# Attention scores from high and low float32r parts of Q and K instead of whole float32

**Profile.** One profiled execution on the slowest core, in us unless ns is written; L12 is line 12 of the kernel. 1 busy time (PEld: TensorE's weight loads), 2 busy tenths in 40 slices (PEclk: granted clock), 3 DMA queues, 4 the chain that ended last, 5 costly groups with the idle time before them and its releaser, 6 DMA issues.

```text
span 593.2 us, 11721 instructions
## 1 busy us (share of the span) xinstructions
PE 515.7 (87%) x3393; PEld 437.7 (74%) x3393; DVE 362.3 (61%) x1463; ACT 346.7 (58%) x1040; POOL 261.2 (44%) x279
## 2 busy tenths in 40 slices
PE   3666897998998999698998798998798989989991
PEld 2665696887767779566888677888577979878991
DVE  4876958678444755745755656656647584445462
ACT  4142475766555776255785265884356768878620
POOL 2054550177877300477200677100775007767154
PEclk9989899999999999999999899999899999999997
DMA  7922122433411220312121312123112135284143
GB/s 229 318 92 71 51 82 77 114 97 92 129 54 50 68 79 2 112 53 67 51 67 36 92 53 68 37 67 86 49 54 77 33 91 152 85 237 116 45 129 88
DMA packets 76555, 52.66 MB, mean 89 GB/s; under 512 B 5968, under 2 KB 72400, under 8 KB 76496
## 3 DMA queue, kind: packets, MB, share of 16 engines
q1 hardware_dynamic: 68304, 35.14, 20.7%
q0 software_dynamic: 8192, 16.79, 9.5%
HBM read 26.35 MB, written 25.56 MB: 88 GB/s over the span
## 4 chain that ended last, share of the span: by engine, by line
PE 59%; DVE 19%; issue 9%; POOL 5%; ACT 4%; DMA 3%; SPq 0%; POOLq 0%; DVEq 0%; ACTq 0%
PE ps L940 13%; PE ps L803 7%; PE ps L805 6%; PE ps L804 6%; PE ps L984 6%; PE ps L961 5%; PE ps L1008 5%; PE ps L996 3%; PE ps L956 3%; POOL slots L599 3%; POOL gath L612 2%; PE ps L866 2%; DVE xg L1173 2%; DVE x L1243 2%; PE ps L829 2%
## 5 line engine op out<-in xcount | busy, mean ns | idle before, releaser
L612 POOL DMA_INDIRECT gath<-slot_out,slot x128 | 121.9, 952 | 189.8 <-issue 158.8
L599 POOL DMA_INDIRECT slots<-xg,slot x128 | 126.5, 988 | 111.1 <-DVE slot L1227 73.0
L730 ACT ACTIVATE silu<-ps 128x256 f32<-128x256 f32 x248 | 96.0, 387 | 98.8 <-PE ps L805 97.8
L940 PEld LDWEIGHTS ps<-weights_out,hidT 128*128 128x128 f32 x736 | 107.1, 190 | 20.9 <-issue 8.1
L940 PE MATMUL ps<-weights_out,hidT 128*128 x736 | 114.0, 277 | 2.3 <-ACT yb L738 0.8
L1257 DVE TENSOR_TENSOR hid<-silu,ps 128x256 f32<-128x256 f32 x184 | 76.7, 417 | 43.1 <-ACT silu L730 41.9
L803 PE MATMUL ps<-weights,rowsT_hi 128*128 x184 | 89.0, 484 | 11.5 <-DVE rowsT_lo L1042 11.2
L1042 DVE TENSOR_TENSOR rowsT_lo<-ps,rowsT_hi 128x128 fp32r<-128x128 f32 x184 | 53.2, 289 | 68.8 <-ACT rowsT_hi L752 66.9
L750 ACT COPY hidT<-ps 128x256 f32<-128x256 f32 x184 | 68.6, 373 | 24.9 <-PE ps L961 19.0
L961 PE MATMUL ps<-ident,hid 128*128 128x128 f32 x368 | 70.7, 274 | 3.0 <-DVE hid L1257 3.0
L805 PE MATMUL ps<-weights,rowsT_hi 128*128 x184 | 72.7, 395 | 0.0
(11 more groups left out here) (126 smaller groups left out, 926.3 us busy)
## 6 DMA issues: line engine op xcount, KB each, us to landing
xs<-slots SPq DMA_DIRECT2D x40, 256.0 KB
slot_out<-yb SPq DMA_DIRECT2D x8, 768.0 KB, 4.6
slot_out<-yb SPq DMA_DIRECT2D x8, 704.0 KB, 4.6
x<-in_L_attn_x SPq DMA_DIRECT2D x4, 512.0 KB, 6.7
slots<-yb SPq DMA_DIRECT2D x4, 512.0 KB, 6.6
slots<-xg,slot POOLq DMA_INDIRECT x128, 2.2
gath<-slot_out,slot POOLq DMA_INDIRECT x128, 2.5
out<-x SPq DMA_DIRECT2D x8, 256.0 KB, 3.1
```

What stands on the lines that cost most here:

```text
L599: nc.gpsimd.indirect_dma_start(out=slots_d[u % 2][:, :], out_offset=bass.IndirectOffsetOnAxis(ap=slots[u % 3][:, k, t:t + 1], axis=0), in_ ...
L612: nc.gpsimd.indirect_dma_start(out=gath[:, u % 2, t, k, :], out_offset=None, in_=y_d[u % 2][:, :], in_offset=bass.IndirectOffsetOnAxis(ap= ...
L730: nc.scalar.activation(silu[:, i % 2, :], ps[:, MID_BANK + i % 2, 0:F], ACT.Silu).then_inc(silu_done, 1)
L940: last = nc.tensor.matmul(ps_y, hidden_of(g, c), out_weights_of(g, c), start=c == 0, stop=c == FC - 1)
```

**Timings so far.**

| what | value |
|---|---|
| median of 3 runs | 600.08 us (597.47 to 600.49) |
| the profiled execution: its time, its span | 595.06 us, 593.2 us |
| TensorE (PE) matmuls busy | 515.7 us (87%) |
| VectorE (DVE) busy | 362.3 us (61%) |
| ScalarE (ACT) busy | 346.7 us (58%) |
| chain that ended last, shares | PE 59%, DVE 19%, issue 9%, POOL 5%, ACT 4%, DMA 3% |
| of it the score matmuls, line 984 | 6% |

**Computes.**

```python
def _L0_attn_ref(x, W_qkv, b_qkv):          # x: 4 x 1024 x 128
    qkv = jnp.einsum('bsd,ed->bse', x, W_qkv) + b_qkv
    q, k, v = jnp.split(qkv, 3, axis=-1)     # one head of 128
    score = jnp.einsum('bqd,bkd->bqk', q, k)
    causal = jnp.tril(jnp.ones((s, s), dtype=bool))
    score = jnp.where(causal, score, -jnp.inf)
    attn = jax.nn.softmax(score / math.sqrt(ATTN_DIM), axis=-1)
    y = jnp.einsum('bqk,bkd->bqd', attn, v)
    return y

x = x + 0.5 * _L0_ffn_ref(_layernorm(x), ...)   # 8 experts, the 2 best of each token, and a shared one
x = x + _L0_attn_ref(_layernorm(x), ...)
x = x + 0.5 * _L0_ffn_ref(_layernorm(x), ...)
```

**Patch.** ScalarE's copy of Q and K now writes float32r (the high part), and a new VectorE operation for each of the four blocks writes the rest, block plus bias minus high part (the low part). Consumers wait for the low parts. The score of a query tile is formed by three float32r products (high by high, low by high, high by low). Column blocks are up to 512 wide and at least 256: the first query tile computes 256 columns of which 128 are used, and the second block of query tile 4 also computes 256.

```diff
+                + [(49 + 5 * c, "qk_low", c) for c in range(4)]
...
-        qkT = sb("qkT", [P, 2, S])
+        qkT_hi = sb("qkT_hi", [P, 2, S], F32R)
+        qkT_lo = sb("qkT_lo", [P, 2, S], F32R)
...
-                    nc.scalar.activation(qkT[:, k // 2, half(k % 2)], ps[:, qk_bank(k), :], ACT.Identity,
-                                         bias=bias_qk[:, k // 2:k // 2 + 1]).then_inc(qk_done, 1)
+                    nc.scalar.activation(qkT_hi[:, k // 2, half(k % 2)], ps[:, qk_bank(k), :], ACT.Identity,
+                                         bias=bias_qk[:, k // 2:k // 2 + 1]).then_inc(qk_hi_done, 1)
...
-                        pe.wait_ge(qk_done, 4 * b + 2 + c)
+                        pe.wait_ge(qk_lo_done, 4 * b + 2 + c)
...
-                        ks = slice(k0, min(k0 + 512, (i + 1) * P))
-                        nc.tensor.matmul(score_bank(i)[:, ks], qkT[:, 0, qs], qkT[:, 1, ks],
-                                         start=True, stop=ks.stop < (i + 1) * P)
+                        ks = slice(k0, min(k0 + 512, max(k0 + 2 * P, (i + 1) * P)))
+                        split_matmul(score_bank(i)[:, ks], qkT_hi[:, 0, qs], qkT_lo[:, 0, qs],
+                                     qkT_hi[:, 1, ks], qkT_lo[:, 1, ks], stop=ks.stop < (i + 1) * P)
...
+                if what == "qk_low":
+                    dve.wait_ge(qk_hi_done, 4 * b + k + 1)
+                    nc.vector.scalar_tensor_tensor(
+                        qkT_lo[:, k // 2, half(k % 2)], ps[:, qk_bank(k), :], bias_qk[:, k // 2:k // 2 + 1],
+                        qkT_hi[:, k // 2, half(k % 2)].bitcast(F32), ALU.add, ALU.subtract).then_inc(qk_lo_done, 1)
```

More of the change, by code:

```diff
@@ L382, in build @@
         out_stored = sem("out_stored")
-        attT_done, qk_ps, qk_done = sem("attT_done"), sem("qk_ps"), sem("qk_done")
+        attT_done, qk_ps = sem("attT_done"), sem("qk_ps")
+        qk_hi_done, qk_lo_done = sem("qk_hi_done"), sem("qk_lo_done")
         v_ps, v_done = sem("v_ps"), sem("v_done")
@@ L488, in wait_last_side_bank @@
             elif kind == ATTN_IN:
-                eng.wait_ge(qk_done, 4 * (u + 1))
+                eng.wait_ge(qk_lo_done, 4 * (u + 1))
         def ln_of(kind):
@@ L864, in attn_in_part @@
                     if k == 3:
-                        pe.wait_ge(qk_done, 4 * b + 1)
+                        pe.wait_ge(qk_lo_done, 4 * b + 1)
                     nc.tensor.matmul(ps[:, qk_bank(k), :], wqkv[:, m * D:(m + 1) * D], attT[:, half(h)],
@@ L968, in attn @@
                     pe.wait_ge(hid_done, end)
-                    pe.wait_ge(qk_done, 4 * (b + 1))
+                    pe.wait_ge(qk_lo_done, 4 * (b + 1))
                 if i == 1:
```

**Outcome.** The kernel now needs 0.52% less time.

| | time, median | ratio to before, 95% interval |
|---|---|---|
| before | 599.9 us (8 runs, 597.47 to 600.69) | |
| after | 595.98 us (8 runs, 593.81 to 597.36) | 0.9948 (0.9929 to 0.9968) |

The medians lie 3.9 us apart. The ratio of 0.9948 makes the kernel 0.5% faster, 3.1 us, and its interval makes that 1.9 to 4.3 us. The two profiles that go with these times must not be subtracted whole. Where the time went is read stage by stage.

The account below looks back on a forecast made before the run. The prediction took TensorE to set the pace of the attention stage. It counted 3.5 us gained minus 0.7 us for low parts, about 3 us less, giving 597 us, range 593 to 601.

Parts of the forecast that it names:

- The price of a score: Attention score matmuls: 36 column blocks at 0.215 us before, 38 at 0.175 after, gaining 1.1 us a unit, 4.4 over four.
- What arrives of it: Attention stage: early query tiles have little slack and the last exponential stays on the chain, so 3.5 of 4.4 us arrive.
- The cost of the low parts: Sixteen VectorE operations at about 0.68 us, 11 us in all, mostly in its idle time; 0.7 us on the path.
- The sum: Whole kernel: 3.5 us of gain arriving minus 0.7 us for the low parts, about 3 us less.
- The rival: VectorE's low parts: all 11 us on the path against 4 saved, about 607 us; slower by over 0.5% got 0.11.
- The padding: First and fifth query tiles' scores: one extra column block each, making 38 blocks at 0.175 us, 6.7 us a unit.

**Why the prediction was right, and which of its terms was not borne out.**

The main cause: TensorE sets the pace of the attention stage, and three float32r products take less of it than one whole float32 product. With the products alone, and no low parts made, the kernel took 594.89 us, 4.1 us less than before (ratio 0.9932, 0.9914 to 0.995); with the low parts made and the whole float32 product kept, 599.62 us, ratio 1.0009 (0.9991 to 1.0028). Both ratios are to 23 runs of before with a median of 598.96 us. The kernel after took 595.98 us against 599.9.

- **The price of a score.** The prediction took 0.215 us for 128 columns of whole float32 and 0.175 for three float32r products, and from that a gain of 1.1 us a unit. The last query tile bears it out: six products of 0.23 us, 1.4 us, in place of 1.72.
- **What arrives of it.** Of 4.4 us the prediction counted on 3.5, because the early query tiles have little slack and the last exponential stays on the chain. Over the attention of unit 0, at full clock, the stretch from the last expert work before it to the first behind it went from 28.62 us to 27.71: 0.9 a unit, 3.6 us in four. The loss is where it was looked for: between the fourth and fifth query tile the step became 0.14 us longer, since TensorE waits there for maximum and exponential, and the 7.2 us from the last score to the end of the stage did not move. Ahead of the later units' attentions TensorE's granted clock falls to 0.50 for about 4 or about 7 us, which varies from one execution to the next; compared at like clock, the gain there is about 1.0 us (unit 1: 29.81 to 28.71 with the shorter fall, 30.56 to 29.51 with the longer).
- **The cost of the low parts: the term that was not borne out.** The prediction put 0.7 us on the path for the sixteen VectorE operations. They take 0.75 us each, 12 us in all, and the traces show none of it on the path. TensorE was busy for the whole of 203 to 225 us with them as without them. From the first expert tile behind one attention to the last one before the next, the three stretches took 56.13, 55.92 and 55.89 us before, 55.86, 55.92 and 55.90 after (a second profile of each is within 0.2 us), and 56.08, 55.90 and 56.72 with the low parts made but not used. In the last of these the granted clock had fallen to 0.50 from 366 to 368 us, ahead of that unit's first low part at 384 us. The times do not decide it: the ratio of the kernel with the low parts made but not used allows -0.5 to 1.7 us, and the kernel with three products and no low parts was 1.1 us faster than after in the median, not told apart by the spread of their runs. One loss in the traces stays open: in the four profiles with both low parts and float32r products, 0.3 to 1.0 us go near 138 us, at a wait of VectorE for a gather, rows fetched by index (0.75 to 1.43 us long, 0.43 to 0.46 in the other four). The first low part starts 20 us later, so this is no wait behind one; its cause was not found.
- **The sum.** With 3.6 to 4.0 us arriving and nothing given up for it, the sum would be that and not 3. The medians, 3.9 us apart, fit the larger sum; the ratio's 3.1 us, and 3.0 us against the 23 runs of before, fit the smaller, and the interval holds both. That 597 us lay within 1.1 of the measured time is therefore no proof of the term of 0.7.
- **The rival.** All the low parts on the path, 607 us, falls with the kernel that makes them and keeps the whole float32 product: it took 599.62 us.
- **The padding** to 256 columns was counted in the price and is not what brings the gain: without it the kernel took 594.51 us (ratio 0.9915, 0.9882 to 0.9948), no slower than with it; three float32r products of 128 columns took 0.28 us and of 256 took 0.36.

A check on the pace: with a fourth float32r product the kernel took 600.27 us, and the stage of unit 0 grew by 1.71 us of the 2.2 that the product needs; half of what is missing is missing at the one step where TensorE waits for the softmax, the other half in the first three query tiles. A further cut in the score's products would likely not pay in full for the same reason; that was not tried.

What stays open: how much of the gain the clock takes back, below. At like clock the stages account for 3.6 to 4.0 us. If the longer stretches at low clock are tied to the float32r scores, some 1.7 us of that is lost, and 2.3 us would be left; the interval of the measurement, 1.9 to 4.3 us, holds both. The prediction had no term for this, so if it is so, its 3 us were met partly by luck.

**What to carry to other kernels.**

Before splitting a float32 product into float32r parts, read from the chain what one product of each kind takes at your column count: here 0.86 us whole against 3 x 0.23 at 512 columns, so the gain is a fifth of the score and not more. The low parts showed no cost on the path here, where the engine that makes them had been busy for 12.62 of 22 us and no wait for them ended last; look at busy time by stretch, not over the whole span. And follow the shortened work to the next wait: a stage in which one engine is the last to end in nearly every step still hands part of the gain to the softmax at the steps that were near it.

**What the runs showed of the hardware that was not expected.**

**The clock ahead of the attention.** In the last 10 us or so before the attention of units 1 to 3, VectorE is busy for most of the time (8.38 of 10 us from 236 to 246 us before) and TensorE has gaps (busy 7.32 of those 10 us and 2.00 of the next 4), and then its granted clock falls to 0.50, that is from 2.4 to 1.2 GHz, and the attention starts at that level. In the first profile of before (the first two rows) it was low for about 4 us, in that of after (the last two) for about 7:

```profile
246.00:250.00 4.00, 2.00 (x15) 1.60 (x14) 3.06 (x13) 1.67 (x2) 3.02 (x4) 1.00 0.17 49
250.00:254.00 4.00, 3.46 (x15) 2.59 (x12) 1.58 (x5) 1.27 (x5) 3.09 (x4) 0.57 0.19 53
```

```profile
246.00:250.00 4.00, 2.25 (x10) 1.75 (x9) 2.94 (x10) 1.67 (x2) 3.08 (x4) 0.63 0.24 61
250.00:254.00 4.00, 4.00 (x20) 3.57 (x18) 1.30 (x4) 1.22 (x5) 3.08 (x4) 0.52 0.19 52
```

A page of the Trainium skill, "TensorE: Matmul & The Clock Gate", section What's actually happening, tells of a gate that sets TensorE's clock by how busy it has lately been; the fall here agrees with that, as it came behind 4 us in which TensorE was busy for 2.00.

The longer stretch came in 11 of 12 places in the four profiles whose three float32r products made shorter scores (after twice, products alone, not padded), and in 2 of 9 with whole float32 scores (before twice, low parts alone). But it also came in 2 of 3 places with a fourth product, where the scores take longer than whole float32 ones (the stretch over unit 0 was 29.42 us against 28.62) and the clock was at 0.51 from 249 to 256 us and at 0.52 from 423 to 430 us. So the shortness of the scores alone does not explain it. It may go with the float32r products, or only vary by execution: these are five profiles against three. It cost about 0.8 us in two pairs that can be compared: the stretch over the attention of unit 1 took 29.51 us with it and 28.71 without, both with the kernel after. With whole float32, unit 3 took 30.55 us with it (low parts alone) and 29.70 without (before). Three units, 0.8 us and 0.92 - 0.22 of the places make the 1.7 us named above. The mean granted clock of the timed runs does not settle it: 0.969 for 23 runs of before, 0.966 for 8 of after, and 0.966 too for 10 with whole float32 and the low parts alone. What the longer stretch goes with was not tried.

**Short float32r products.** Three float32r products of 128 columns took 0.28 us and of 256 columns 0.36, so the half with fewer columns saved 0.08 us and not 0.18.

**What the profile pair hides.** Executions of one kernel differ in places that the change doesn't touch: in the profile of after TensorE waited 2.9 us for a load of rows at 530 us, and its clock was at 0.50 behind it (534 to 536 us), in the first profile of before 1.9 us and no fall; the second profile of before lost 1.7 us there against the first, with no change at all. By the starts of ScalarE's silu the profile of after was 1.17 us ahead at tile 208 of 248 and 1.47 behind at tile 224, 2.6 us lost in that one place, in a pair whose medians say 3.9 us faster.
